# Expert results added into four sums in memory by indexed transfers, instead of stored and gathered

**Trace summary.** One profiled execution on the slowest core, in us unless ns is written; L12 is line 12 of the kernel. 1 busy time (PEld: TensorE's weight loads), 2 busy tenths in 40 slices (PEclk: granted clock), 3 DMA queues, 4 the chain that ended last, 5 costly groups with the idle time before them and its releaser, 6 DMA issues.

```text
span 1556.7 us, 38388 instructions
## 1 busy us (share of the span) xinstructions
PE 1344.4 (86%) x9265; PEld 1220.7 (78%) x9267; DVE 852.4 (55%) x3412; ACT 911.3 (59%) x2383; POOL 722.3 (46%) x868
## 2 busy tenths in 40 slices
PE   4847888888888989999999999999878787888886
PEld 4736777777887879898989898988777776777876
DVE  6963544444544534444444444433456776667767
ACT  2414555555565666666666666666545565566655
POOL 7726666666666602323223222100666666566662
PEclk9967998889798899999999999999879999899989
DMA  7154343442222217777767777654232232232321
GB/s 232 42 201 141 130 164 123 148 139 91 85 87 90 88 55 217 211 213 222 225 210 212 211 213 221 195 160 148 85 88 82 84 89 83 80 89 86 89 82 50
DMA packets 151276, 212.47 MB, mean 136 GB/s; under 512 B 20929, under 2 KB 126146, under 8 KB 150210
## 3 DMA queue, kind: packets, MB, share of 16 engines
q1 hardware_dynamic: 117442, 114.41, 23.8%
q0 software_dynamic: 33792, 97.56, 20.0%
HBM read 111.24 MB, written 100.66 MB: 136 GB/s over the span
## 4 chain that ended last, share of the span: by engine, by line
PE 70%; DVE 9%; issue 8%; another core or an unknown queue 7%; ACT 3%; SPq 2%; DVEq 0%; ACTq 0%; DMA 0%
PE psS L960 19%; PE psS L833 10%; PE psT L847 5%; PE psT L944 5%; PE psO L969 4%; PE psM L969 4%; PE psV L820 3%; PE psQ L780 2%; PE psT L861 2%; PE psV L791 2%; PE psT L860 1%; PE psQ L801 1%; PE psT L859 1%; PE psM L879 1%
## 5 line engine op out<-in xcount | busy, mean ns | idle before, releaser
L658 POOL DMA_INDIRECT shared_mem<-slot_outs,idx_st x256 | 274.2, 1071 | 156.5 <-issue 80.3
L599 POOL DMA_INDIRECT slot_rows<-x_out_st,idx_st x256 | 258.6, 1010 | 155.7 <-issue 60.1
L960 PEld LDWEIGHTS psS<-sm,wt 128*128 128x128 f32 x2560 | 297.8, 191 | 41.4 <-ACT sm L1220 37.9
L960 PE MATMUL psS<-sm,wt 128*128 128x128 f32 x2560 | 323.9, 280 | 4.2 <-ACT sm L1220 1.9
L833 PE MATMUL psS<-kT,qz 128*128 128x192 f32 x1024 | 250.5, 368 | 24.9 <-issue 14.0
L1235 ACT COPY wt<-shared_mem 128x512 f32 x320 | 197.8, 619 | 101.5 <-issue 99.3
L1134 ACT COPY prT<-psT 128x384 f32<-128x384 f32 x256 | 121.9, 476 | 213.0 <-remote 135.4
L1126 ACT ACTIVATE pr<-sm,nmax 128x192 f32<-128x192 f32 x512 | 205.1, 449 | 39.1 <-issue 18.7
L833 PEld LDWEIGHTS psS<-kT,qz 128*128 128x128 f32 x1024 | 182.0, 209 | 26.6 <-issue 22.3
L847 PE MATMUL psT<-ident,pr 128*128 128x128 f32 x768 | 141.4, 297 | 65.8 <-ACT prT L1134 52.1
L1537 DVE CUSTOM_DVE_ANT_0 sm<-psS,pr 128x192 f32<-128x192 f32 x512 | 162.1, 354 | 64.3 <-issue 63.5
(11 more groups left out here) (266 smaller groups left out, 2455.9 us busy)
## 6 DMA issues: line engine op xcount, KB each, us to landing
pr<-slot_rows SPq DMA_DIRECT2D x160, 256.0 KB, 3.2
slot_outs<-sm SPq DMA_DIRECT2D x160, 256.0 KB, 2.4
slot_rows<-wt SPq DMA_DIRECT2D x16, 512.0 KB
shared_mem<-in_L_ffn_We_gate POOLq DMA_DIRECT2D x56, 128.0 KB, 3.7
shared_mem<-in_L_ffn_We_up POOLq DMA_DIRECT2D x56, 128.0 KB, 3.9
shared_mem<-in_L_ffn_We_down POOLq DMA_DIRECT2D x56, 128.0 KB, 3.8
x_all<-in_L_attn_x SPq DMA_DIRECT2D x4, 1024.0 KB, 9.2
xn_tiles<-sm SPq DMA_DIRECT2D x32, 128.0 KB, 1.7
```

The lines of the kernel that those rows point to most:

```text
L599: pool.indirect_dma_start(slot_rows, bass.IndirectOffsetOnAxis(ap=idx_st[:, j, k:k + 1], axis=0), x_out_st[:, j % 2, :], None).then_inc(sc ...
L658: pool.indirect_dma_start(rows_in[:, j, k, :], None, slot_outs, bass.IndirectOffsetOnAxis(ap=idx_st[:, j, k:k + 1], axis=0)).then_inc(rows ...
L960: last = mm(psS[:, j % 2, (2 * a + n) * P:(2 * a + n + 1) * P], wt[j % 2][:, a, c, n * F:(n + 1) * F], xsT[:, j % 2, a, c, :], start=(c == ...
```

**Timings so far.**

| what | value |
|---|---|
| median of three runs | 1564.54 us |
| the profiled execution: its time, its span | 1558.26 us, 1556.7 us |
| busy shares of the span: TensorE, VectorE, ScalarE, GpSimd | 86%, 55%, 59%, 46% |
| experts, 590 to 800 us: TensorE, VectorE, ScalarE busy | 208.00, 98.65, 142.76 of 210 us, granted clock 1.00 |
| transfers in that stretch | 216 GB/s, busy share 0.71 |
| first attention, 300 to 420 us: TensorE, VectorE, ScalarE, GpSimd busy | 101.66, 58.61, 69.09, 74.69 of 120 us, granted clock 0.89 |
| second attention, 1300 to 1500 us: the same four | 169.38, 142.61, 119.62, 129.01 of 200 us, granted clock 0.93 |
| weighted adds of gathered rows on VectorE | 256, 483 ns each, 123.6 us |
| picks of weights on VectorE (590 to 1070 us) | 254, 278 ns each and 82 ns to read the sum |
| copies of results out of the banks on VectorE | 692 ns each, one a pair |

**Reference program.**

```python
x = L0_attn_x                        # 4 x 1024 x 256
xn = layernorm(x)
return x + attention(xn) + ffn(xn)   # local window of 128, 16 heads, plus 64 pooled latent tokens

def ffn(x):
    scores = sigmoid(x @ gate_w.T)                  # 64 experts
    sc = scores + gate_bias
    # the best 4 of 8 groups of experts (by the sum of a group's two highest sc), then the best 8 experts
    tidx = top_k(masked_by_group(sc), 8)
    tw = scores[tidx]
    tw = 2.5 * tw / (tw.sum(-1) + 1e-20)
    y = 0
    for e in range(64):                             # each token counts for its 8 experts
        y += w_dense[:, e] * ((silu(x @ We_gate[e]) * (x @ We_up[e])) @ We_down[e])
    return y + (silu(x @ Ws_gate) * (x @ Ws_up)) @ Ws_down
```

**Patch.** The results no longer go to slots in memory. A row of `slot_rows` now has 288 words instead of 256, and behind the normalised row it carries the token's eight slots, its eight weights and its token number; so the weights are picked and normalised in the first attention stage, ahead of the scatter. In the experts' loop VectorE reads a row's weight and token from these words, weights the result on the way out of the bank, and GpSimd adds it by an indexed transfer with an addition to one of four arrays in memory (`sums`); the same array comes up again two pairs later, and the next transfer to it waits for the one before. The four arrays are cleared in the first attention stage. ScalarE's queue issues the loads of the pairs, SyncE's queue those of the experts' weights. In the second attention stage SyncE loads the four sums of a block with plain transfers, and VectorE adds them with three operations a block.

```diff
-XS, YS = 4, 2
+XS, YS = 4, 4
+SUMS = 4
+ROW = 288
+META = 2 * K + 1
...
             def stage_scatter(j, i, first):
...
-                sp.dma_start(x_out_st[:, j, :], xn_tiles[2 * i + j]).then_inc(scatter_in[j], 16)
+                sp.dma_start(x_out_st[:, j, 0:D], xn_tiles[2 * i + j]).then_inc(scatter_in[j], 16)
+                if j == 0:
+                    sp.wait_ge(meta_ready, i + 1)
+                at = meta[:, bass.ds(2 * i + j, 1), :].rearrange("p a n -> p (a n)")
+                with nc.allow_non_contiguous_dma("17 words a row"):
+                    sp.dma_start(x_out_st[:, j, D:D + META], at).then_inc(scatter_in[j], 16)
...
+            def clear_sums(n):
+                for b in range(SUMS):
+                    rows_of = sums[b].rearrange("(n p r) d -> n p (r d)", p=P, r=SROWS)[n]
+                    sp.dma_start(rows_of, zeros[:, 0:SROWS * D]).then_inc(cleared, 16)
...
-                sp.dma_start(xs[:, j, :, :], slot_pairs[u]).then_inc(xs_in[j], 16)
-            def store_pair(j, u):
-                sp.wait_ge(y_kept, u + 1)
-                sp.dma_start(out_pairs[u], ys[:, j % YS, :, :]).then_inc(y_out[j % YS], 16)
...
+            def load_sums(j, t):
+                for b in range(SUMS):
+                    at = sums[b][0:T, :].rearrange("(t p) d -> t p d", p=P)[t]
+                    sp.dma_start(sums_in[:, j, b, :], at).then_inc(sums_ready[j], 16)
...
-                    pool.indirect_dma_start(rows_in[:, j, k, :], None, slot_outs,
-                                            bass.IndirectOffsetOnAxis(ap=idx_st[:, j, k:k + 1], axis=0)
-                                            ).then_inc(rows_ready[j], 16)
...
+            def add_rows(j, u, turn):
+                pool.wait_ge(y_kept, u + 1)
+                pool.sem_inc(blocks_begun, 1)
+                for a in range(2):
+                    b = j % 2 * 2 + a
+                    if not (isinstance(turn, int) and turn == 0):
+                        pool.wait_ge(added[b], 16 * turn)
+                        pool.sem_inc(blocks_begun, 1)
+                    pool.indirect_dma_start(sums[b], bass.IndirectOffsetOnAxis(ap=row_idx[:, j, a:a + 1], axis=0),
+                                            ys[:, j, a, :], None, compute_op=ALU.add).then_inc(added[b], 16)
...
+            def load_pair(j, u):
+                act.dma_start(xs[j], slot_pairs[u]).then_inc(xs_in[j], 16)
+
+            def step(j, g, nth, final, ahead=True):
                 u = g * XS + j
                 if not final:
                     keep_weights((j + 1) % XS, u + 1, nth == 0)
                 silu(j, u, nth < 2)
                 if not final:
                     keep_tiles((j + 1) % XS, u + 1, nth == 0)
+                if ahead and nth > 0:
+                    act.wait_ge(row_meta, u)
+                    load_pair((j + XS - 1) % XS, u + XS - 1)
...
+            def pick_weights(n, t, places):
                 for k in places:
...
+                    v.scalar_tensor_tensor(w_waste[:, n, k, :], flat(sc_t), flat(slot8)[:, k:k + 1], flat(scores_t),
+                                           ALU.is_equal, ALU.mult, accum_out=flat(w8)[:, k:k + 1]).then_inc(picked, 1)
+
+            def share_weights(i):
+                w = w8[:, bass.ds(2 * i, 2), :]
+                dve.wait_ge(picked, 2 * K * (i + 1))
+                then_of = lambda ins, n: (ins.then_inc(pick_steps, 1), dve.wait_ge(pick_steps, 4 * i + n))
+                for n in range(2):
+                    row = w8[:, bass.ds(2 * i + n, 1), :].rearrange("p a n -> p (a n)")
+                    last = v.scalar_tensor_tensor(w_waste[:, n, 0, 0:K], row, 1.0, row, ALU.mult, ALU.max, accum_out=wsum[:, n:n + 1])
+                then_of(last, 1)
+                then_of(v.tensor_scalar(wsum[:], wsum[:], 1e-20, None, ALU.add), 2)
+                then_of(v.reciprocal(wsum[:], wsum[:]), 3)
+                then_of(v.tensor_scalar(wsum[:], wsum[:], SCALE, None, ALU.mult), 4)
+                v.tensor_tensor(w, w, bcast(wsum[:], K, 2), ALU.mult).then_inc(meta_ready, 1)
...
+                    picks_at = range(0 if nth else 3, 7)
+                    if picking and ahead and s in picks_at:
...
+                    if picking and ahead and s == 7:
+                        share_weights(i + 1)
...
-            def combine(t, j, terms):
+            def combine(t, j, turn, terms):
                 for k in terms:
                     if k == 0:
-                        dve.wait_ge(rows_landed, t + 1)
+                        dve.wait_ge(sums_ready[j], 16 * SUMS * turn)
+                        ins = v.tensor_tensor(sums_in[:, j, 0:2, :], sums_in[:, j, 0:2, :], sums_in[:, j, 2:4, :], ALU.add)
                     else:
-                        dve.wait_ge(combine_steps, (K - 1) * t + k)
-                    row = rows_in[:, bass.ds(j, 1), k, :].rearrange("p a d -> p (a d)")
-                    ins = v.scalar_tensor_tensor(x_all[:, t, :], row, w8[:, t, k:k + 1], x_all[:, t, :], ALU.mult, ALU.add)
-                    ins.then_inc(combine_steps if k < K - 1 else combined, 1)
+                        dve.wait_ge(combine_steps, 2 * t + k)
+                        ins = v.tensor_tensor(x_all[:, t, :], x_all[:, t, :], sums_in[:, j, k - 1, :], ALU.add)
+                    ins.then_inc(combine_steps if k < 2 else combined, 1)
 
             def attention(start, combining):
                 nth = min(start, 2)
+                if combining:
+                    for b in range(SUMS):
+                        dve.wait_ge(added[b], 16 * (PAIRS // 2 - 1))
                 keep_q(start, 0, nth)
                 if combining:
-
-                    for j in range(YS):
-                        dve.wait_ge(y_out[j], 16 * (PAIRS // YS))
+                    for b in range(SUMS):
+                        dve.wait_ge(added[b], 16 * (PAIRS // 2))
...
-            def keep_y(j, u, turn, first):
+            def keep_y(j, u):
                 dve.wait_ge(pairs_done, u + 2)
-                if not first:
-                    dve.wait_ge(y_out[j % YS], 16 * turn)
-                v.tensor_copy(ys[:, j % YS, :, :].rearrange("p a d -> p (a d)"), (psM, psO)[j % 2][:]).then_inc(y_kept, 1)
+                dve.wait_ge(row_meta, u + 1)
+                for a in range(2):
+                    last = v.tensor_scalar(ys[:, j, a, :], (psM, psO)[j % 2][:, a * D:(a + 1) * D], row_w[:, j, a:a + 1], None, ALU.mult)
+                last.then_inc(y_kept, 1)
+
+            def keep_meta(j, u, turn):
+                if not (isinstance(turn, int) and turn == 0):
+                    for a in range(2):
+                        dve.wait_ge(added[j % 2 * 2 + a], 16 * turn)
+                if not (isinstance(u, int) and u == 0):
+                    dve.wait_ge(row_meta, u)
+                for a in range(2):
+                    v.scalar_tensor_tensor(w_parts[:, a, :], xs[j][:, a, D:D + K], own_slot[:, j % 2, a:a + 1], xs[j][:, a, D + K:D + 2 * K],
+                                           ALU.is_equal, ALU.mult, accum_out=row_w[:, j, a:a + 1])
+                v.tensor_scalar(row_idx[:, j, :], xs[j][:, :, D + 2 * K], row_at[:], float(T + P), ALU.min, ALU.add)
+                v.tensor_scalar(own_slot[:, (j + 1) % 2, :], own_slot[:, j % 2, :], 2.0 * P, None, ALU.add).then_inc(row_meta, 1)
```

More of the change, by code:

```diff
@@ L50 @@
 ROWS = 4
+LANES = 2
 ROUND = 2.0 ** 23
 MANY = 9
-ZROWS = 4
+ZROWS = 2
+SROWS = 3
 TROWS = 8
@@ L57 @@
 SCATTER_HALVES = 30
+CLEARS = E // ZROWS + SUMS * (T + P) // (P * SROWS)
 FILL = 3e38
@@ L112, in build @@
         ra_t, rb_t, scores_t, sc_t = (table(n) for n in (0, 1, 3, 4))
-        assert RING * WE <= 3 * NB * E
+        assert RING * WE <= 3 * NB * E and LANES * SUMS * D <= 3 * NB * E
         ring_gu = shared_mem[:, 0:RING * 2 * D].rearrange("p (r c n) -> p r c n", r=RING, c=DC)
         ring_d = shared_mem[:, RING * 2 * D:RING * WE].rearrange("p (r n) -> p r n", r=RING)
-        rows_in = shared_mem[:, 0:ROWS * K * D].rearrange("p (j k d) -> p j k d", j=ROWS, k=K)
+        sums_in = shared_mem[:, 0:LANES * SUMS * D].rearrange("p (j n d) -> p j n d", j=LANES, n=SUMS)
         gbias = sb("gbias", [P, E])
@@ L121, in build @@
         top8 = sb("top8", [P, NB, K])
-        slot8 = sb("slot8", [P, NB, K])
+        meta = sb("meta", [P, NB, META])
+        slot8, w8 = meta[:, :, 0:K], meta[:, :, K:2 * K]
         slot_idx = sb("slot_idx", [P, NB, K], U32)
-        w8 = sb("w8", [P, NB, K])
-        wsum = sb("wsum", [P, NB])
+        wsum = sb("wsum", [P, 2])
+        row_at = sb("row_at", [P, 1])
+        own_slot = sb("own_slot", [P, 2, 2])
+        row_w = sb("row_w", [P, YS, 2])
+        row_idx = sb("row_idx", [P, YS, 2], U32)
+        w_parts = sb("w_parts", [P, 2, K])
         rkv_rows = table(2).rearrange("p t e -> p (t e)")[:, 0:4 * P].rearrange("p (j n) -> p j n", j=2)
         lat_rows = table(2).rearrange("p t e -> p (t e)")[:, 4 * P:8 * P]
-        tail_zeros = table(2).rearrange("p t e -> p (t e)")[:, 0:TROWS * D]
```

(135 more changed lines are left out.)

71 lines of the change are left out of this document (24 added, 47 removed).

**Estimate beforehand.** TensorE paces the experts until ScalarE becomes the limit by about 0.1 us a pair; no engine is full in the attention stages. Terms +16 - 22 - 5 + 14 + 5 give +8 us: 1572 us, range 1535 to 1630.

**Effect.** The edit cost 4.9% of the run time.

The changed kernel takes 1640.88 us, the median of eight runs (1639.08 to 1642.91), against 1564.34 us beside it: a ratio of 1.0494, 95% interval 1.0476 to 1.0512. The profiled execution took 1640.44 us, its span is 1638.6 us.

What follows compares the result with a forecast made beforehand.

Steps and rivals of the forecast that it cites:

- two adding transfers of 0.96 us within a pair of 3.18 us: Experts' loop: GpSimd issues two adding transfers a pair, 0.96 us each plus some 0.3 us between, 2.5 of 3.18 us.
- -22 us, and -5 us at the very end, as VectorE loses its adds: Second attention: six cheaper adds replace sixteen of 483 ns a body; freed latent wait -22 us, final adds some -5 us.
- The 19.8 us that TensorE's latent product waited: Second attention: TensorE's latent product waits 19.8 us behind VectorE's adds; most of this wait should be freed.
- +14 us for the picks: First attention takes over the picks, 16 of 0.36 us a body with a chain of five small operations: about +14 us.
- ScalarE's issue of the loads: +16 us: Experts' loop: issuing a pair's loads costs ScalarE 0.5 us, making it the limit by about 0.1 us a pair: +16 us.
- The slack of 0.43 us a pair: Experts' loop: ScalarE sits idle only 0.43 us of a 3.18 us pair, before the silu.
- The handover: +5 us: More setup on GpSimd and the wait for the last adds before the second attention: +5 us.
- The 3.2 us "to landing for a plain scatter": Experts' loop: a plain scatter lands in 3.2 us, against 6.4 us until each sum comes up again; adding expected to fit.
- its tail, an adding transfer that lands too late: Experts' loop: the slow tail, an adding transfer landing later than 6.4 us, which would hold up every pair.

**Why the prediction was wrong.**

The forecast was 1572 us, +8 us; the kernel took 1640.88 us, against 1564.34 us before. That it came out slower, as forecast, owes more to luck than to the sum: +8 us was the balance of +16 us in the experts, -22 us in the second attention (the handover to it counted in) and +14 us in the first, and these stages moved by +72, -104 and +113 us. The step that failed is the same in all three: the forecast looked at GpSimd's indexed transfers only for whether they fit into GpSimd's own time, priced an adding one like a copying one, and put at nothing what they do to the other engines.

1. **The main cause.** The change made GpSimd issue indexed transfers in long rows with only 0.30 us between them, and during such a row ScalarE and VectorE begin late on what TensorE hands them. In one row of fourteen transfers a tanh began 12.7 us after its product was done, right after the last transfer. This lengthened the first attention from 470.1 to 582.7 us. With the scatter's transfers only moved to later points of the attention, none left out, this stage took 489.2 us, and the whole kernel 1544.09 us, 0.985 of the time before (0.9773 to 0.9919).

2. **The experts: two adding transfers of 0.96 us within a pair of 3.18 us.** This step failed in its price. The 0.96 us came from a plain scatter; an adding transfer holds GpSimd for 1.56 us, 3.73 us for the two of a pair with the gaps, and a pair had taken 3.2 us. The stage grew from 520.7 to 592.9 us. Halving the bytes left both the 1.56 us and the stage (591.5 us) as they were, so it is not the data. The Trainium skill, "DMA: Bandwidth & Descriptors", section "SWDGE vs HWDGE vs iDMA", says that for transfers issued by GpSimd a processor of GpSimd computes the descriptors, and that an addition on the way needs this path. A cost by rows and not by bytes agrees with it: 1.56 us for 128 rows, whether of 1 KB or of half that. What makes the addition cost 0.60 us more no run shows.

   A second limit lies at about the same height, by chance as far as the runs show. With rows written instead of added the transfer cost 0.96 us, GpSimd was free for half the time, and the stage still took 593.4 us. In its trace 124 of 159 steps from pair to pair took 3.25 us on average and 35 took 5.2 us; in one of these ScalarE's silu began 4.3 us after its product was done, 1.41 us after a row of five transfers, and TensorE's next products took 3.78 us instead of 2.02 us, as the granted clock had fallen (1.00 over the 10 us before, 0.56 over the 7 us from there). Without the transfers the stage took 523.6 us, with one adding transfer a pair 528.5 us. The data moved is an unlikely cause: the kernel before moved 201 GB/s in this stage with pairs of 3.2 us, the kernel with rows written 185 GB/s.

3. **The second attention: -22 us, and -5 us at the very end, as VectorE loses its adds.** The sign was right, the cause was not, and the size was -103.6 us. In the kernel before with the gathers left out and all adds kept, this stage took 363.0 us instead of 467.0 us. The 19.8 us that TensorE's latent product waited were read as a price of the adds, though the trace named no cause ("issue"); without the gathers the same wait was 3.7 us with every add in place. It was a small part of the price of the 256 gathers, which the profile books mostly as "remote" and "issue", with no name. Of that price, 39 us are TensorE's products at a granted clock of 0.92 instead of 0.99. The relief from the adds was worth some 12 us: with no transfers of GpSimd in the way the stage took 363.0 us with the old adds and 351.2 us with the new ones, one run each.

4. **The first attention: +14 us for the picks.** 19 us remained with the scatter moved, for the picks, their transfers and the scatter's new places together, so this term may have been about right; no run shows it by itself. What the forecast left out is that the scatter now waits for the picks. The trace of after has 149.6 us of that wait, and the scatter, once late, made up for it in the long rows of point 1.

5. **ScalarE's issue of the loads: +16 us.** The size of the issue was about right, its effect was not: the idle time before the weight copies grew from 101.5 to 174.7 us, 0.46 us a pair against 0.5 us forecast. The slack of 0.43 us a pair took it in, and the experts without GpSimd's transfers were only 2.9 us longer than before, less than two traces of the loop before differ.

6. **The handover: +5 us.** TensorE waited 7.94 us at the start of the second attention for the last adds, and the first tanh of the stage came about 12 us later after the experts' last product than with the experts' transfers left out. That is more than forecast, and it hides what the cheaper adds gained in this stage.

One more reading was wrong. The 3.2 us "to landing for a plain scatter" are the landing of SyncE's loads of the pairs; the trace shows no landing of the scatter. So the forecast had no measured base for its tail, an adding transfer that lands too late. That tail did not come either: where the profile names the landing of an earlier sum as what GpSimd waited for, the wait was 0.31 us at most. What set the pace was the time to issue one, for which the forecast had no tail. The numbers were there to doubt the attention stages: both ran at 81 to 85% TensorE with no full engine, and GpSimd was issuing transfers through both of them.

What stays open is how GpSimd's transfers make other engines begin late: the runs show when it happens, not whether the signal, the engine that waits for it or something else is held up.

**What to carry to other kernels.**

Treat indexed transfers from GpSimd as a possible cost to every engine that takes work over while they are issued, not only to GpSimd: space them, and when one is made to wait for something new, ask what will space those that follow. Do not price a transfer that adds by one that copies. When a stage has no full engine and waits that the profile can't name, leave out the engine that seems harmless before counting on relief from the one that looks busy.

**What the runs showed of the hardware.**

- An indexed transfer of 128 rows holds GpSimd for 0.96 us when it writes and 1.56 us when it adds, with 0.30 us between two; adding rows of 512 bytes took the same 1.56 us as rows of 1 KB.
- While GpSimd issues them in a row, work on TensorE's products begins late. A block of the first attention took 36.4 us with rows of up to sixteen transfers and 30.6 us with the same transfers in rows of up to eight. The second attention's 16 blocks took 467 us with gathers in rows of mostly four to six and 363 us with none, at a granted clock of 0.92 and 0.99.
- The Trainium skill, "Perfetto Trace Analysis", section "DMA Instruction — SWDGE (GPSIMD)", says that the profile's span of such an instruction ends when its descriptors are written, not when the data has moved. GpSimd's plain loads of the experts' weights in the kernel before agree: each shows as 0.70 us, and its data landed 3.7 us after the issue. For the indexed transfers no landing is shown.
- The busy share of the transfer engines is no measure of what is left: with rows added it was 0.96 at 184 GB/s, with the same rows written 0.60 at 185 GB/s, and the stage was equally long.
